# Rows of negated maxima: one transposing matmul per query tile for four heads, and four copies of three rows

### Which function is being tuned?

```python
scores = jnp.einsum('bhqd,bhkd->bhqk', q, k) / hd ** 0.5
scores = jnp.where(causal, scores, -jnp.inf)      # self attention only
attn = jax.nn.softmax(scores, axis=-1)
o = jnp.einsum('bhqk,bhkd->bhqd', attn, v)
```

### What does the change do?

The three parts of the four heads now stand in one tile of 4 x 32 columns per query tile, zero in the columns that hold no part. One matmul per query tile turns all 128 columns, so that head j's three rows come out at partitions 32j to 32j+2 of one PSUM slot. Four copies, one per head, bring them to rows 96 to 98 of `qs`. The tile is no longer doubled, it is zeroed once at the start, and the planner's two durations are other ones.

```diff
 HOP, EARLY, FETCHED, PACE = 0.15, 0.3, 4.0, 1.0
 PE_US = {"m_turn": 0.9, "m_in": 3.4, "m_z": 3.4, "m_bc": 1.7, "m_A": 6.8, "m_rep": 0.9, "m_G": 0.4, "m_zT": 1.7,
          "m_U": 1.7, "m_J": 1.7, "m_y": 2.0, "m_out": 3.4, "x_turn": 1.7, "s_turn": 1.7, "r_turn": 1.7, "x_ctx": 0.5,
-         "split": 1.7, "values": 1.3, "neg_rows": 0.5, "sums": 0.6, "spread": 0.7, "o_proj": 0.9, "logits": 1.6,
+         "split": 1.7, "values": 1.3, "neg_rows": 0.25, "sums": 0.6, "spread": 0.7, "o_proj": 0.9, "logits": 1.6,
          "w_turn": 0.5, "e_bias": 1.7, "up": 1.35, "down": 1.55}
 OUT_US = {"m_turn": 0.9, "m_in": 1.0, "m_z": 1.0, "m_bc": 0.4, "m_A": 1.9, "m_rep": 2.5, "m_G": 0.6, "m_zT": 1.0,
           "m_U": 1.4, "m_J": 1.0, "m_y": 0.7, "m_out": 0.7, "x_turn": 1.2, "s_turn": 1.6, "r_turn": 1.6, "x_ctx": 0.4,
-          "split": 0.7, "values": 0.4, "neg_rows": 1.0, "logits": 0.2, "w_turn": 0.7, "e_bias": 1.2}
+          "split": 0.7, "values": 0.4, "neg_rows": 2.4, "logits": 0.2, "w_turn": 0.7, "e_bias": 1.2}
 
 
 def flat(t):
 
     def max_rows(self, b, s, n):
         yield 0, self.rows_ready[b, s, n]
-        for j0 in range(0, HG, 2):
-            self.rows_ready[b, s, n] = self.through("act", "neg_rows", b, s, n, j0)
+        self.rows_ready[b, s, n] = self.through("act", "neg_rows", b, s, n)
         yield 1, self.room()
 
     def values_of(self, b, s, n, block, a):
         st, mv, sc = sb("st", [P, HT, 6]), sb("mv", [P, HT, 2]), sb("sc", [P, 4, HT])
         va = sb("va_or_context_and_gl", [P, TT, H, HD + 1])
         mx, mx_rest = sb("mx", [P, 2, QT, HG]), sb("mx_rest", [P, QT, HG])
-        neg = sb("neg", [P, 2, QT, HG, 3], BF16)
+        neg = sb("neg", [P, QT, HG, P // HG], BF16)
         rq = sb("rq", [P, QT, HG])
         lg, top, ex, keep = (sb(n, [P, HT, e]) for n, e in (("lg", E), ("top", 8), ("ex", E), ("keep", E)))
         sm = sb("sm", [P, 2, HT])
                                                  masks_bf[:, 0, :], start=False, stop=True)
                 m.then_inc(psum_full, 1)
 
-            def neg_rows(b, s, n, j0):
-                use = uses["neg_rows", b, s, n, j0]
+            def neg_rows(b, s, n):
+                use = uses["neg_rows", b, s, n]
                 pe.wait_ge(neg_made, unit(b, s, n) + 1)
                 wait_free(pe, use)
-                for j in (j0, j0 + 1):
-                    for t in range(QT):
-                        c0 = (j - j0) * BANK + t * P
-                        m = nc.tensor.matmul(pair(use)[ROWS:ROWS + 3, c0:c0 + P],
-                                             neg[:, unit(b, s, n) % 2, t, j, :], ident_bf[:],
-                                             start=True, stop=True)
+                for t in range(QT):
+                    m = nc.tensor.matmul(pair(use)[:, t * P:(t + 1) * P], neg[:, t].rearrange("p j r -> p (j r)"),
+                                         ident_bf[:], start=True, stop=True)
                 m.then_inc(psum_full, 1)
 
             def second(b, s, n, i, j0):
                 a = max(k0 - q0, 0) if s == SELF else 0
                 diag = s == SELF and k0 >= q0
                 pe.wait_ge(ones_in, 16 * (b + 1))
-                for j in range(0, HG, 2):
-                    wait_evicted(pe, "neg_rows", b, s, n, j)
+                wait_evicted(pe, "neg_rows", b, s, n)
                 wait_free(pe, use)
                 for j in (j0, j0 + 1):
                     base = (j - j0) * BANK
                 nc.scalar.copy((va_x, va)[s][0:ksz, n, :, 0:HD],
                                pair(use)[0:ksz, 0:D].rearrange("p (h d) -> p h d", d=HD)).then_inc(evicted["act"], 1)
 
-            def neg_rows(b, s, n, j0):
-                use, u = uses["neg_rows", b, s, n, j0], unit(b, s, n) % 3
-                wait_full("neg_rows", b, s, n, j0)
-                nc.scalar.copy(qs[ROWS:ROWS + 3, u, j0:j0 + 2, :],
-                               pair(use)[ROWS:ROWS + 3].rearrange("p (j k) -> p j k", j=2)).then_inc(evicted["act"], 1)
+            def neg_rows(b, s, n):
+                use, u = uses["neg_rows", b, s, n], unit(b, s, n) % 3
+                wait_full("neg_rows", b, s, n)
+                for j in range(HG):
+                    m = nc.scalar.copy(qs[ROWS:ROWS + 3, u, j, :], pair(use)[j * P // HG:j * P // HG + 3, 0:QW])
+                m.then_inc(evicted["act"], 1)
 
             def second(b, s, n, i, j0):
                 use, q0 = uses["second", b, s, n, i, j0], n // G * QW
             nc.vector.memset(PS[:, 6:8, :], 0.0).then_inc(const_made, 1)
             own.step(nc.vector.memset(flat(Gm[:]), 0.0))
             own.step(nc.vector.memset(W33[:, :, 0], 0.0))
+            own.step(nc.vector.memset(neg[:], 0.0))
             own.step(nc.vector.memset(pwU[:], 1.0))
             own.step(nc.vector.memset(gC[:], 1.0))
             own.step(nc.vector.memset(gB[:], 1.0))
                 v = U % 2
                 for key in plan.firsts[b, s, n]:
                     wait_evicted(dve, *key)
-                if U >= 2:
-                    wait_full("neg_rows", (U - 2) // (2 * UNITS), (U - 2) // UNITS % 2, (U - 2) % UNITS, HG - 2)
-                own.step(nc.vector.tensor_scalar(neg[:, v, :, :, 0], mx[:, v], -1.0, None, ALU.mult))
-                own.settle()
-                own.step(nc.vector.scalar_tensor_tensor(mx_rest[:], mx[:, v], -1.0, neg[:, v, :, :, 0],
+                if U >= 1:
+                    wait_full("neg_rows", (U - 1) // (2 * UNITS), (U - 1) // UNITS % 2, (U - 1) % UNITS)
+                own.step(nc.vector.tensor_scalar(neg[:, :, :, 0], mx[:, v], -1.0, None, ALU.mult))
+                own.settle()
+                own.step(nc.vector.scalar_tensor_tensor(mx_rest[:], mx[:, v], -1.0, neg[:, :, :, 0],
                                                         ALU.mult, ALU.subtract))
                 own.settle()
-                own.step(nc.vector.tensor_copy(neg[:, v, :, :, 1], mx_rest[:]))
-                own.settle()
-                nc.vector.tensor_tensor(neg[:, v, :, :, 2], mx_rest[:], neg[:, v, :, :, 1],
+                own.step(nc.vector.tensor_copy(neg[:, :, :, 1], mx_rest[:]))
+                own.settle()
+                nc.vector.tensor_tensor(neg[:, :, :, 2], mx_rest[:], neg[:, :, :, 1],
                                         ALU.subtract).then_inc(neg_made, 1)
 
             def recip(b, s, n):
```

### Where does the old version spend its time?

One profiled execution on the slowest core, in us unless ns is written; L12 is line 12 of the kernel. 1 busy time (PEld: TensorE's weight loads), 2 busy tenths in 40 slices (PEclk: granted clock), 3 DMA queues, 4 the chain that ended last, 5 costly groups with the idle time before them and its releaser, 6 DMA issues.

```text
span 3924.6 us, 55141 instructions
## 1 busy us (share of the span) xinstructions
PE 3484.9 (89%) x22721; PEld 2583.2 (66%) x22721; DVE 2053.8 (52%) x3898; ACT 1327.7 (34%) x1854; POOL 750.1 (19%) x601
## 2 busy tenths in 40 slices
PE   4678988899997888899999788899999888789999
PEld 3555554489885455468988455447898745448998
DVE  4564456556554455655655446555565443444444
ACT  1123333433322333343332333343332243343332
POOL 0021110122222121012223120102222211002332
PEclk9788798999998899989999889989999987889999
DMA  2011111111112111001111211100111211201111
GB/s 63 0 38 38 45 37 25 33 30 41 41 45 66 34 49 45 26 22 41 41 41 56 63 40 32 49 22 30 42 41 37 66 51 45 53 22 38 46 49 38
DMA packets 116764, 159.27 MB, mean 41 GB/s; under 512 B 18820, under 2 KB 87574, under 8 KB 116502
## 3 DMA queue, kind: packets, MB, share of 16 engines
q1 hardware_dynamic: 116514, 155.75, 13.8%
HBM read 131.69 MB, written 24.01 MB: 40 GB/s over the span
## 4 chain that ended last, share of the span: by engine, by line
PE 74%; DVE 12%; issue 3%; ACT 3%; POOL 1%; SPq 1%; DMA 0%; DVEq 0%; ACTq 0%; POOLq 0%
PE PS L1215 18%; PE PS L1201 18%; PE PS L869 7%; DVE mx L1714 6%; PE PS L1110 5%; PE PS L1131 5%; PE PS L1078 3%; PE PS L1159 2%; PE PS L1147 2%; PE PS L1139 2%; PE PS L989 2%; PE PS L951 1%; PE PS L975 1%; ACT qs L1325 1%; PE PS L1093 1%
## 5 line engine op out<-in xcount | busy, mean ns | idle before, releaser
L1215 PEld LDWEIGHTS PS<-w,mid 128*128 128x128 f32 x6144 | 803.6, 191 | 41.2
L1215 PE MATMUL PS<-w,mid 128*128 128x256 f32 x6144 | 815.5, 283 | 0.0
L1379 ACT ACTIVATE va_or_context_and_gl<-PS,eb 128x512 f32<-128x512 f32 x512 | 352.6, 689 | 1000.0 <-PE PS L1201 983.4
L1337 ACT ACTIVATE pt<-PS 128x1024 f32<-128x1024 f32 (+4 forms) x512 | 422.2, 862 | 538.1 <-PE PS L1110 268.8
L1859 DVE CAST mid<-va_or_context_and_gl 128x512 fp32r<-128x512 f32 x512 | 231.1, 451 | 637.0 <-ACT va_or_context_and_gl L1379 632.8
L1714 DVE TENSOR_REDUCE mx<-PS 128x4 f32<-128x616 f32 (+5 forms) x480 | 445.3, 958 | 122.7 <-PE PS L1082 81.2
L1110 PE MATMUL PS<-qs,keys 99*128 99x512 bf16 (+4 forms) x1024 | 307.8, 389 | 145.2 <-DVE mx L1714 82.4
L1861 DVE TENSOR_TENSOR mid<-va_or_context_and_gl,mid 128x512 fp32r<-128x512 f32 x512 | 375.1, 733 | 17.6
L1078 PE MATMUL PS<-keys,qs 96*128 96x154 bf16 (+4 forms) x1280 | 273.3, 328 | 73.8 <-DVE mx L1714 32.3
L1960 POOL TENSOR_TENSOR w<-piece,w 128x512 fp32r<-128x512 f32 x128 | 216.7, 1694 | 541.3 <-ACT w L1371 541.3
L1110 PEld LDWEIGHTS PS<-qs,keys 99*128 99x128 bf16 (+1 forms) x1024 | 102.0, 112 | 282.7 <-DVE mx L1714 124.7
(11 more groups left out here) (231 smaller groups left out, 5149.6 us busy)
## 6 DMA issues: line engine op xcount, KB each, us to landing
piece<-in_L_ffn_e_w SPq DMA_DIRECT2D x256, 256.0 KB, 2.6
keys<-k_store SPq DMA_DIRECT2D x48, 192.0 KB, 3.3
xq_store<-parts SPq DMA_DIRECT2D x16, 384.0 KB, 2.7
qs<-xq_store SPq DMA_DIRECT2D x32, 192.0 KB, 3.4
k_store<-parts SPq DMA_DIRECT2D x16, 384.0 KB, 2.5
q_store<-parts SPq DMA_DIRECT2D x16, 384.0 KB, 2.6
keys<-k_store SPq DMA_DIRECT2D x48, 128.0 KB, 3.1
qs<-q_store SPq DMA_DIRECT2D x32, 192.0 KB, 3.4
```

What stands on the lines that cost most here:

```text
L1215: m = nc.tensor.matmul(pair(use)[:, t * D:(t + 1) * D], mid[:, n % (LAG + 1), a, t * P:(t + 1) * P], w2[:, f, bb, :], start=(f == 0 and t ...
L1337: nc.scalar.activation(pt[0:ksz, index % 4, :, a:QW], pair(use).rearrange("p (j k) -> p j k", j=2)[0:ksz, :, a:QW], ACT.Exp, scale=SCALE). ...
L1379: nc.scalar.activation(gl[:, n % 2, :], PS[:, 6 + n % 2, :], ACT.Gelu, bias=eb1[:, e, f:f + 1]).then_inc(gelu_made, 1)
```

### How long did it take before?

| | |
|---|---|
| time, median of 3 runs | 3908.64 us (3906.27 to 3908.88) |
| profiled execution, its own time | 3925.92 us |
| its span in the profile | 3924.6 us, 55141 instructions |
| PE busy | 3484.9 us, 89% |
| VectorE (DVE) busy | 2053.8 us, 52% |
| ScalarE (ACT) busy | 1327.7 us, 34% |
| GpSimd (POOL) busy | 750.1 us, 19% |
| mean granted TensorE clock | 0.917 |

### What did the forecast say?

TensorE was taken to bound the stretch where the change acts, with 74% of the chain of waits on PE. The sum was 3908.6 - 29 - 8 + 10, near 3882 us, range 3856 to 3912.

### What happened to the run time?

Change in run time: +1.3%.

The change made the kernel slower: 3961.44 us (median of 4 runs, 3955.71 to 3972.13) against 3908.76 us for the kernel before in the same session. The ratio is 1.0126, with a 95% interval from 1.0104 to 1.0149, or about 50 us. The profiled execution after took 3964.94 us, with a span of 3963.6 us and a mean granted clock (the share of its full clock that TensorE was given) of 0.900; before it was 0.917. In the four executions after, the clock was 0.898 to 0.903; in those of the kernel before that were measured beside the experiments it was 0.916 to 0.925.

The account below looks back on a forecast made before the run.

Parts of the forecast that it names:

- The step that failed: Transposing matmuls on PE: twelve of sixteen gone per unit, 52 us leave PE; 29 us off the chain, 8 us moving up.
- Four copies were to cost 10 us of their 22: ScalarE row copies from PSUM: 2.36 us a unit instead of 2.01, 22 us in all, of which 10 were charged.
- The way from the maxima to the finished rows: Matmuls before the first copy, then copies: 0.6 and 2.0 us before, 0.4 and 2.36 after, so about equal.
- The planner's other order: Instructions around the change, reordered by the planner because of other durations: no sign, 10 us or so of spread.
- The strongest way to a slower kernel: Freed PE time becomes longer waits for maxima, all 22 us of copies delay the second pass: 3931 us; slower 0.16.

### Why was the prediction wrong?

3882 us were forecast, and 3961 measured. **The main cause: in the attention stages TensorE was granted its lower clock (1.2 instead of 2.4 GHz) for about 640 us instead of 500. Its other work there ran slower, so that PE was busy only 8 us less where some 50 us of matmuls were gone, and it was also idle 47 us longer.**

Taking the small matmuls away lowers the clock. With twelve of the sixteen transposing matmuls of a unit (one of the 64 pieces of the attention) taken away from the kernel before, its order and the length of its copies kept, the kernel took 3939 us against 3911, with about 550 us at half clock. With the changed instructions in the order of the kernel before it took 3975 us, and with twelve useless matmuls a unit added to that 3925 us, at a mean clock of about 0.92 instead of 0.90. The planner's other order lowers it too: with the old instructions in it the kernel took 3950 us, with about 570 us at half clock. How the two share the loss of the change itself stays open, since useless matmuls gave back only 15 us there.

The runs also show what the clock costs. Over 36 executions of the unchanged kernel, with clocks from 0.916 to 0.925, the span rose by 0.38 us for every us more at half clock (slope of a straight line through them; it takes in the waits that go with a lower clock). By itself this doesn't tell a cause from a companion; the useless matmuls do. An estimate from that slope and the means of the recorded spans and clocks, over whole executions: the 160 us more at half clock of the change are worth 62 us, where it lost 50; the 93 us more of the old instructions in the new order 36 us, where they lost 38; the 100 us more of the twelve matmuls taken away 38 us, where that lost 27. So the order's loss, too, goes with the clock, and at an equal clock the missing matmuls, by this estimate, give back some 12 us.

- *The step that failed: that fewer matmuls take their own time off, 29 us on the chain of waits and 8 us of work that moves up behind it.* The size of what was removed was right (50 us forecast as 52). The step took the speed of the matmuls that stay as given, that is, it put the clock at nothing without a reason. Over the whole span PE was busy 3476.5 us after and 3484.9 before, so the work that stayed took some 42 us longer (50 less 8); the second pass's matmuls, which nobody touched, went from 389 to 413 ns each. Idle time grew by 47 us (span less busy, 439.7 to 487.1); 42 and 47 less 50 are the 39 us by which the spans differ. The trace before showed the granted clock at 0.83 to 0.89 in the attention stages, against 0.95 to 0.98 in the windows that hold the mixture, a sign that the clock was in play where the change acts, which the forecast left unread. The lowest and the highest of those windows:

```profile
730.00:1240.00 510.00, 486.92 (x3057) 419.47 (x3055) 268.55 (x481) 166.59 (x251) 127.75 (x89) 0.95 0.15 44
3540.00:3924.00 384.00, 376.03 (x2357) 339.39 (x2356) 180.39 (x353) 122.35 (x191) 101.43 (x59) 0.98 0.14 42
```

- *Four copies were to cost 10 us of their 22.* Right in kind: alone they cost 15 us, with an interval from 9 to 24 that holds the 10. One took 577 ns where 590 had been assumed.
- *The way from the maxima to the finished rows was to stay equal.* It did: from the end of the last VectorE step to the end of the last copy, 4.95 us before and 5.01 us after, as means over the 64 units in the two traces.
- *The planner's other order was given no sign and 10 us of spread.* Mis-sized: with the old instructions, in one PSUM slot, the new order alone took 3950 us against 3913. With the new instructions it was the better of the two (3961 us against 3975), but not clear of noise. With the useless matmuls in the changed kernel 3947 us were measured, about as much as with the old instructions in its order: what stays comes with the order. Its trace shows 29 us more idle time of PE in the attention stages beside the lower clock; what in the order brings the two about was not resolved.
- *The strongest way to a slower kernel* was told as longer waits for the maxima with all copies on the path, 3931 us. The waits for the maxima before the second pass hardly changed (207 us before, 218 after, weight loads and matmuls together); the way that came about was not on the list.

### What carries over to other kernels?

Where a stage's granted clock is well below full, price a cut in TensorE work from that stage's clock too: small matmuls between dependent steps may pay for themselves by the clock they keep up. Compare the durations of untouched matmuls and the clock by stage before looking for a new wait. Where the clock varies between executions of one kernel, their times give its price. When a change feeds a planner, run the new instructions in the old order and the reverse, since the two effects need not add.

### What did the runs show of the hardware?

The clock fell while PE was busy. In the kernel with the changed instructions in the old order, from 1524.04 us of its trace, PE was busy 9.18 of 9.39 us at full clock, with no wait of more than 0.21 us, and then ran 17.27 us at half clock (granted 0.51), busy throughout; four matmuls that had taken 1.13 us took 2.08. The Trainium skill, page "TensorE: Matmul & The Clock Gate", section "HAM oscillation — how this bites in real kernels", ties a falling clock to waits between bursts of matmuls. The trace agrees that the clock varies with what TensorE does, but a wait right before it doesn't explain this fall. Useless work that covered 58.8 us made that kernel 50 us faster (3975 to 3925 us). Why the small matmuls keep the clock up, no run shows.
